# Modulation sums folded into their biases, and a new order around the feed-forward's second chunk, on eight cores

### What is the reference?

```python
mod = t @ Wm + bm
shift_a, scale_a, gate_a, shift_ff, scale_ff, gate_ff = jnp.split(mod, 6, axis=-1)
y_mod = _ln(y) * (1 + scale_a[:, None]) + shift_a[:, None]
...
scale_c, shift_c = jnp.split(t @ Wc + bc, 2, axis=-1)
y_norm = _ln(y) * (1 + scale_c[:, None]) + shift_c[:, None]
y_mod = y_norm * (1 + scale_ff[:, None]) + shift_ff[:, None]
h = jax.nn.gelu(y_mod @ W1 + b1)
ff_y = h @ W2 + b2
...
mods = jax.nn.silu(c) @ adaln_w + adaln_b
x_mod = _rms(x) * (1.0 + scale_msa[:, None, :]) + shift_msa[:, None, :]
```

### What does the change do?

The ones that VectorE added to the scales after each product are added once, by GpSimd, to the bias columns. ScalarE then reads scales and shifts straight from `mods`, and the copies into `scal` go. GpSimd's split of the second weight is cut in a first quarter ahead of the second chunk's root and three after it, and the third chunk's root comes right after them. In TensorE's order the second chunk's transposes come ahead of the fourth hidden pair, in ScalarE's its columns ahead of the fourth gelu, and in VectorE's `part_u(1)` ahead of `part_h(0, 3)`.

```diff
-        scal = sb("scal", [P, 8, KD])
-        SH_A, SC_A, SC_FF, SH_FF, SH_MSA, SC_MSA, SH_MLP, SC_MLP = range(8)
+        scal = sb("scal", [P, 2, KD])
+        SC_FF, SH_FF = (scal[:, i, :] for i in range(2))
...
         mods = sb("mods", [P, 22])
+        SH_A, SC_A, SH_MSA, SC_MSA, SH_MLP, SC_MLP = (mods[:, i:i + KD] for i in (0, 2, 14, 16, 18, 20))
...
@@ -560,6 +561,11 @@
             pool.wait_ge(consts, 7)
             g.memset(half_pi[:, :], float(np.pi / 2)).then_inc(consts, 1)
 
+
+            pool.wait_ge(ld_small, 16)
+            for scales in (bias22[:, 2:4], bias22[:, 8:12], bias22[:, 14:22].rearrange("p (a b c) -> p a b c", a=2, b=2)[:, :, 1, :]):
+                g.tensor_scalar(scales, scales, 1.0, None, AD).then_inc(ones_added, 1)
+
             pre = Steps(pool, pool_pre)
 
             def ts(out, in0, s1, s2, op0, op1=None):
@@ -615,12 +621,16 @@
                 for k in range(lo.shape[1]):
                     for z in range(0, lo.shape[2], BANK):
                         n = slice(z, min(z + BANK, lo.shape[2]))
-                        ins = g.tensor_tensor(out=lo[:, k, n], in0=w[:, k, n], in1=hi[:, k, n].bitcast(F32), op=SU)
-                ins.then_inc(done, 1)
+                        g.tensor_tensor(out=lo[:, k, n], in0=w[:, k, n], in1=hi[:, k, n].bitcast(F32), op=SU).then_inc(done, 1)
+
+            def w2_low(lo, hi):
+
+                four = lambda w: w.rearrange("p (a b) d -> p a (b d)", b=2)[:, lo:hi, :]
+                low_of(four(w2_lo[:, :, :]), four(w_ff2), four(w2_hi[:, :, :]), w2_parted)
 
             rstd("ff", 0)
             pool.wait_ge(w1_high, 1)
-            pool.wait_ge(scal_set, 2)
+            pool.wait_ge(scal_set, 1)
             applied("ff", 0)
             low_of(w1_lo, w_ff1, w1_hi, w1_parted)
 
@@ -642,17 +652,17 @@
                 xx = chunk(c)
                 g.tensor_tensor(out=xx, in0=xx, in1=out_bias[:, 0, :].unsqueeze(1).to_broadcast([P, OT, D]), op=AD).then_inc(x_biased, 1)
 
+            pool.wait_ge(w2_high, 1)
+            w2_low(0, 1)
             rstd("ff", 1)
-            pool.wait_ge(w2_high, 1)
-            pool.wait_ge(xn_ready, OT * (NO["ff", 1] + 1))
-            low_of(w2_lo[:, :, :].rearrange("p (a b) d -> p a (b d)", b=2), w_ff2.rearrange("p (a b) d -> p a (b d)", b=2),
-                   w2_hi[:, :, :].rearrange("p (a b) d -> p a (b d)", b=2), w2_parted)
+            applied("ff", 1)
+            w2_low(1, 4)
+            rstd("ff", 2)
             pool.wait_ge(ld_rows, 16)
             gate_bias(1)
             pool.wait_ge(ld_brow, 16)
             gated_bias(0)
             add_bias(0)
-            rstd("ff", 2)
             applied("ff", 2)
             gate_bias(2)
             gate_bias(3)
@@ -703,8 +713,8 @@
                 g.memset(slot_view(z)[:, :, SLOTS:, :], 1.0).then_inc(tails_set, 1)
             applied("ff", 3)
             add_bias(2)
-            pool.wait_ge(w1_parted, 1)
-            pool.wait_ge(w2_parted, 1)
+            pool.wait_ge(w1_parted, 4)
+            pool.wait_ge(w2_parted, 4)
             pool.wait_ge(h_ready, HP)
             g.memset(v_all[:, :, :, DH:2 * DH], 0.0).then_inc(v_ones_set, 1)
             pool.wait_ge(v_ones_set, 1)
@@ -942,9 +952,8 @@
             pre(v.tensor_copy(TS_, PHI))
             e = ts(PO, PO, R_, 0.5, M, AD, after=e)
             f = tt(a, a, b, SU, after=f)
+            dve.wait_ge(ones_added, 3)
             take_mods(0, 4, FF_OUT, 1)
-            pre(v.tensor_copy(scal[:, SH_A], m2(0)))
-            v.tensor_scalar(scal[:, SC_A], m2(2), 1.0, None, AD).then_inc(scal_set, 1)
             v.scalar_tensor_tensor(out=TC, in0=PHI, scalar=-1.0, in1=PHI, op0=M, op1=ALU.min).then_inc(trig_args, 1)
             e = ts(PO, PO, R_, 1.0, M, AD, after=e)
             f = stt(a, full, PHL, a, M, AD, after=f)
@@ -1025,12 +1034,10 @@
             s5_scan(3)
             norm_apply("ff", 0)
             take_mods(6, 14, P67[:, BANK:], 3)
-            pre(v.tensor_scalar(m2(8), m2(8), 1.0, None, AD))
-
-            stt(scal[:, SC_FF], m2(10), 1.0, m2(8), AD, M)
-            tt(scal[:, SH_FF], m2(12), m2(8), M, after=pre.n - 1)
+
+            tt(scal[:, :, :], mods[:, 10:14].rearrange("p (a k) -> p a k", a=2), m2(8).unsqueeze(1).to_broadcast([P, 2, KD]), M)
             reach(dve, pre_steps, pre.n)
-            v.tensor_tensor(out=scal[:, SH_FF], in0=scal[:, SH_FF], in1=m2(6), op=AD).then_inc(scal_set, 1)
+            v.tensor_tensor(out=SH_FF, in0=SH_FF, in1=m2(6), op=AD).then_inc(scal_set, 1)
             pick(0)
             s5_residual(2)
             pick(2)
@@ -1044,13 +1051,8 @@
             part_h(0, 1)
             part_h(0, 2)
             take_mods(14, 22, FF_OUT, 4)
-            pre(v.tensor_copy(scal[:, SH_MSA], m2(14)))
-            pre(v.tensor_scalar(scal[:, SC_MSA], m2(16), 1.0, None, AD))
-            pre(v.tensor_copy(scal[:, SH_MLP], m2(18)))
-            dve.wait_ge(pre_steps, pre.n)
-            v.tensor_scalar(scal[:, SC_MLP], m2(20), 1.0, None, AD).then_inc(scal_set, 1)
+            part_u(1)
             part_h(0, 3)
-            part_u(1)
             norm_apply("ff", 2)
             refill(3)
 
@@ -1315,7 +1317,7 @@
                     if sc is None:
                         ins = a.activation(dst[:, k, :], src, ACT.Copy)
                     else:
-                        ins = a.activation(dst[:, k, :], src, ACT.Identity, scale=scal[:, sc, k:k + 1], bias=scal[:, sh, k:k + 1])
+                        ins = a.activation(dst[:, k, :], src, ACT.Identity, scale=sc[:, k:k + 1], bias=sh[:, k:k + 1])
                     ins.then_inc(u_ready, 1)
 
             def s5_columns(c):
@@ -1329,7 +1331,7 @@
                 a.activation(spare[:, :, :], x_tok[:, tok(0), :], ACT.Copy, scale=own[:, q:q + 1]).then_inc(spare_set, 1)
 
             act.wait_ge(consts, 8)
-            act.wait_ge(scal_set, 1)
+            act.wait_ge(mods_used, 1)
             s5_columns(0)
             act.wait_ge(trig_args, 1)
             cosine(prm[:, 24:25])
@@ -1372,7 +1374,7 @@
                 a.activation(gate[:, i], bank, ACT.Copy).then_inc(gates_copied, 1)
 
             def ff_columns(c):
-                act.wait_ge(scal_set, 2)
+                act.wait_ge(scal_set, 1)
                 if c == 0:
                     evacuate("ff", c, u_first, SC_FF, SH_FF)
                     return
@@ -1383,7 +1385,7 @@
 
             def k_columns(c):
                 reach(act, kv_ready, 0 if c < 2 else c - 1 + (c - 2 >= OWN_AT))
-                act.wait_ge(scal_set, 3)
+                act.wait_ge(mods_used, 4)
                 evacuate("k", c, u_k[c % 2], SC_MSA, SH_MSA)
 
             def gelu(c, p):
@@ -1457,8 +1459,9 @@
             act.wait_ge(gates_mm, 1)
             gate_in(1, P67[:, D:2 * D])
             mod_rows_of(3, FF_OUT)
-            gelus(0, 2, HP)
+            gelus(0, 2, 3)
             ff_columns(1)
+            gelus(0, 3, HP)
             act.wait_ge(gates_mm, 2)
             gate_in(2, P67[:, 0:D])
             gate_in(3, P67[:, D:2 * D])
@@ -1779,14 +1782,14 @@
             mod_rows(3, FF_OUT, silu_b, [(w_ada, m) for m in (0, 2, 6, 8)])
             hidden_first(2, 3)
             mod_columns(3, FF_OUT)
+            norm_T("ff", 1)
             hidden_first(3, HP)
-            norm_T("ff", 1)
             pe.wait_ge(gates_copied, 1)
             gate_rows(P67[:, 0:D], w_ada, silu_b, 2)
             gate_rows(P67[:, D:2 * D], w_ada, silu_b, 5).then_inc(gates_mm, 1)
-            pe.wait_ge(w1_parted, 1)
+            pe.wait_ge(w1_parted, 4)
             hidden(1, 0, 1)
-            pe.wait_ge(w2_parted, 1)
+            pe.wait_ge(w2_parted, 4)
             ff_out(0, 0)
             ff_out(0, 1)
```

More of the change, by code:

```diff
@@ L286, in build @@
             pre pool_pre act_pre consts pads_set zeros_set v_ones_set rope_args rope_trig rope_w bias_gated x_biased turn_rate turn_sign turn_w turned sizes
-            trig_args trig_done act_silu cond_ready mod_rows_mm mod_rows_in mods_mm mods_used scal_set dgate_ready gate_a_mm gates_mm gates_copied
+            trig_args trig_done act_silu cond_ready mod_rows_mm mod_rows_in mods_mm mods_used ones_added scal_set dgate_ready gate_a_mm gates_mm gates_copied
             gates_done w_gated w1_high w2_high w1_parted w2_parted u_high u_parted h_high h_parted tails_set bneg cw_scales cw_parts cg_ready ddiag_ready decay_ready
@@ L296, in build @@
          pre_steps, pool_pre, act_pre, consts, pads_set, zeros_set, v_ones_set, rope_args, rope_trig, rope_w, bias_gated, x_biased, turn_rate, turn_sign, turn_w, turned, sizes,
-         trig_args, trig_done, act_silu, cond_ready, mod_rows_mm, mod_rows_in, mods_mm, mods_used, scal_set, dgate_ready, gate_a_mm, gates_mm, gates_copied,
+         trig_args, trig_done, act_silu, cond_ready, mod_rows_mm, mod_rows_in, mods_mm, mods_used, ones_added, scal_set, dgate_ready, gate_a_mm, gates_mm, gates_copied,
```

### Where does the old version spend its time?

The page is one execution under the profiler, slowest core; times in us unless marked ns, Lnnn a source line. Parts: engine busy times, 40 slices in busy tenths (PEclk is TensorE's granted clock), DMA queues, the critical chain, the costliest instruction groups (busy, mean ns, idle before and its releaser), DMA issues.

```text
span 221.1 us, 3764 instructions; the slowest of 8 cores (219.4 to 221.1 us)
## 1 busy us (share of the span) xinstructions
PE 198.1 (90%) x1380; PEld 134.7 (61%) x1380; DVE 162.3 (73%) x385; ACT 114.5 (52%) x190; POOL 72.5 (33%) x102
## 2 busy tenths in 40 slices
PE   8787898997699998999796898889999989998995
PEld 3456686775699698699575544334344434534992
DVE  3999989589607588969897989888989888204221
ACT  6155960548107717643885614346575676844120
POOL 3136101959874747326826144106000000001000
PEclk9999999999589999999999999999999999999998
DMA  5999992000000000054037072470000000000001
GB/s 87 283 276 268 364 319 77 4 0 0 3 3 0 0 0 3 0 100 93 0 59 132 4 142 48 127 264 3 1 3 0 1 3 1 4 0 0 3 0 47
DMA packets 19586, 15.04 MB, mean 68 GB/s; under 512 B 13488, under 2 KB 17008, under 8 KB 19568
## 3 DMA queue, kind: packets, MB, share of 16 engines
q1 hardware_dynamic: 19568, 14.80, 25.0%
HBM read 11.38 MB, written 0.26 MB: 53 GB/s over the span
## 4 chain that ended last, share of the span: by engine, by line
issue 29%; DVE 26%; PE 24%; POOL 10%; DMA 7%; ACT 3%; SPq 1%; POOLq 0%; DVEq 0%; ACTq 0%
PE P L1671 5%; DMA s_buf<-in_L_cond_w_w 4%; PE P L1659 4%; POOL s_buf L690 3%; PE P L1688 3%; PE P L1983 3%; DVE h_lo L1011 3%; PE P L1631 2%; DMA x_tok<-in_x 2%; POOL nrm L585 2%; DVE bn L788 2%; POOL s_buf L633 2%; PE P L1972 1%; DVE xn L804 1%; PE P L1977 1%
## 5 line engine op out<-in xcount | busy, mean ns | idle before, releaser
L1186 DVE TENSOR_REDUCE pmax<-P 128x1 f32<-128x512 f32 x64 | 41.7, 687 | 4.5 <-PE P L1825 4.4
L1536 ACT ACTIVATE s_buf<-P 128x1024 f32<-128x1024 f32 x32 | 32.6, 1024 | 15.6 <-PE P L1867 15.3
L585 POOL TENSOR_TENSOR nrm<-nrm,minus_half 128x2 f32<-128x2 f32 x13 | 10.7, 826 | 53.5 <-DVE nrm L784 52.8
L1577 PE MATMUL P<-zeros_bf 128*128 128x512 bf16 x99 | 26.6, 400 | 1.1 <-DVE zeros_bf L884 1.0
L1825 PE MATMUL P<-work,q_st 96*128 96x512 bf16 x64 | 23.4, 384 | 3.3 <-DVE pmax L1186 1.5
L1395 ACT ACTIVATE s_buf<-P,small 128x256 f32<-128x256 f32 x32 | 13.4, 469 | 15.0 <-PE P L1659 6.5
L1879 PE MATMUL P<-s_buf,v_all 128*32 128x256 f32 x256 | 20.2, 391 | 0.1
L1671 PE MATMUL P<-w_hi,h_hi 128*128 128x256 f32 x64 | 19.9, 311 | 0.0
L1867 PE MATMUL P<-q_st,work 98*128 98x256 bf16 x128 | 19.3, 273 | 0.1
L1671 PE MATMUL P<-w_lo,h_hi 128*128 128x256 f32 x64 | 18.8, 293 | 0.0
L1671 PE MATMUL P<-w_hi,h_lo 128*128 128x256 f32 x64 | 18.7, 293 | 0.0
(11 more groups left out here) (236 smaller groups left out, 426.7 us busy)
## 6 DMA issues: line engine op xcount, KB each, us to landing
v_all<-in_L_cond_W SPq DMA_DIRECT2D x2, 1024.0 KB, 16.7
work<-in_L_cond_adaln_w SPq DMA_DIRECT2D x1, 1536.0 KB, 20.4
s_buf<-in_L_cond_w_w SPq DMA_DIRECT2D x2, 640.0 KB, 8.1
work<-in_L_cond_Wm SPq DMA_DIRECT2D x1, 768.0 KB, 10.4
w_qkv<-in_L_cond_qkv_w SPq DMA_DIRECT2D x1, 768.0 KB, 11.7
s_buf<-in_L_cond_w_w SPq DMA_DIRECT2D x1, 704.0 KB, 5.5
x_tok<-in_x SPq DMA_DIRECT2D x2, 256.0 KB, 6.9
work<-in_L_cond_Wm SPq DMA_DIRECT2D x1, 512.0 KB, 6.3
```

The source lines that it names most:

```text
L585: g.tensor_tensor(out=nrm[:, z, 2, :], in0=nrm[:, z, 1, :], in1=minus_half[:, 0:OT], op=ALU.pow).then_inc(rstd_ready, 1)
L1186: v.tensor_reduce(out=pmax[:, m, hd, t, half:half + 1], in_=bank, axis=AX.X, op=ALU.max).then_inc(bank_used, 1)
L1536: a.activation(probs[:, b % (PV_LAG + 1), :], (P01, P23)[b % 2][:, :], ACT.Exp).then_inc(p_ready, 1)
L1577: mm(bank, zeros_bf[:, :], zeros_bf[:, :].unsqueeze(1).to_broadcast([P, BANK // P, P]), start=True, stop=True)
```

### What were the times without the change?

| | us |
|---|---|
| time, median of 3 runs (range) | 221.89 (221.84 to 222.16) |
| profiled execution, its own time | 222.87 |
| its span on the slowest core | 221.1 |
| spans of the 8 cores | 219.4 to 221.1 |
| TensorE busy (products) | 198.1 (90%) |
| VectorE busy | 162.3 (73%) |
| ScalarE busy | 114.5 (52%) |
| GpSimd busy | 72.5 (33%) |
| mean granted TensorE clock of the slowest core | 0.981 |

### Did it help?

The edit saved 1.7% of the run time.

| | kernel before | changed kernel |
|---|---|---|
| time, median of undisturbed runs | 222.18 | 218.31 |
| ratio, 95% interval | | 0.9831 (0.9811 to 0.9851) |
| profiled execution, its own time | 222.87 | 218.58 |
| spans of the 8 cores | 219.4 to 221.1 | 214.6 to 216.8 |
| TensorE, VectorE, ScalarE, GpSimd busy | 198.1, 162.3, 114.5, 72.5 | 196.6, 163.2, 115.1, 73.8 |

Applied to 222.18 us the ratio gives 218.4 us, 3.8 us less. Three of the changed kernel's six runs were disturbed (228.8 to 231.2 us, with a low clock on two cores of one die), and such runs of every kernel are left out of all comparisons.

The account below looks back on a forecast made before the run. The prediction took TensorE's wait for u_lo, the second chunk's low part, to bound the stretch. It summed 3.3 + 2.5 + 0.2 - 1.0 = 5.0 us, giving 216.9 us, range 215.0 to 219.4 us.

Parts of the forecast that it names:

- The end of u_lo: Second chunk's low part on VectorE: u_hi near 52.2 us, GpSimd free near 53.4, u_lo ends near 54.0, 3.3 us sooner.
- The clock: TensorE behind the wait for u_lo: clock stays full, 5.1 us at half clock is work of about 2.5, giving 2.5 us.
- what the copies cost: VectorE between mods and h_lo: copies and sums of the modulation, part of its work before u_lo, are gone; no separate size.
- The quarter ahead of the root: Way to slower: the split's quarter holds up VectorE, root and second norm by up to 1.46 us; 222.9 us, slower 0.04.
- The 0.2 us put down for fewer small VectorE operations: Earlier in the kernel on VectorE: fewer small operations, estimated to give 0.2 us.
- The 1.0 us held back for the later chain: Later chain of VectorE, ScalarE and GpSimd: may not pass on 1.0 us of the gain, so that was taken off.

### Why the prediction held, and where its steps did not

The forecast was 216.9 us, 5.0 us less than before, and the time came to 218.4 us, 3.8 us less.

**Main cause.** TensorE waited for u_lo, the low part of the second chunk's input. VectorE delivered it late because its operations on two SBUF operands, and small copies too, last at least until the GpSimd operation beside them ends, above all GpSimd's splits of the second weight. The changed kernel has u_lo 3.2 us sooner on five cores and 2.0 us on three (9.77 and 10.90 instead of 12.94 us, counted on each core from the start of x_own, the sum that VectorE makes ahead of the second chunk's norm). On core 5, the slowest, it ends at 54.13 instead of 56.36 us, TensorE's stop falls from 2.44 to 0.90 us, and the granted clock stays at 1.00, the level of 2.4 GHz, where it had been 0.50, 1.2 GHz, for over 5 us. The new order does this without the fold of the ones into the biases, with which the kernel took 218.4 us and without it 217.6 us. GpSimd's order is a large part of it: the order on TensorE, ScalarE and VectorE alone, with GpSimd's as before and no fold, gave 220.2 us; u_lo ended at 55.59 us on core 5 and the clock fell on four of the eight cores. With the fold and these three orders, but GpSimd's as before, it was 219.36 us (one run), with the clock full on all cores.

**The end of u_lo.** The step said 54.0 us, for u_hi near 52.2 us and the end of the third split near 53.4 us. On core 5 they were 54.13, 51.13 and 53.58 us. That the first agrees so well is in part luck. The forecast was made in the times of core 7, which came to x_own 0.9 us later than core 5 (44.33 and 43.41 us in the kernel before). From there it puts u_lo's end at 9.7 us; measured were 9.8 us on five cores, and 10.9 us on cores 4, 5 and 7, where the collision told below occurred. So the step is right where there is no collision, 3.2 us for the 3.3 us forecast, and 2.0 us with it.

**The clock.** The step said 2.5 us. With 11 products on zeros in TensorE's wait and nothing else changed, the clock stayed full on all eight cores, the attention's first products started 2.3 us sooner on core 5 and the kernel took 1.4 us less (ratio 0.9936, 0.9921 to 0.9952). The term is sized right for the slowest cores; on five of the eight the half clock lasted less long, and there it was worth 1.5 us (28.3 and 26.8 us from x_own to the attention). What is missing at the end comes from a second fall: on two cores of that run the clock fell again at 115 to 125 us, they ended 0.6 to 0.9 us behind the six others, and the slowest core sets the time. In the changed kernel too the slowest core has a new dip, 0.67 at 115 to 120 us, and that part of its chain, from 114.33 to 125.41 us, takes 0.6 us more than before (118.58 to 129.02 us). The forecast had no such term, and why some cores fall there and others do not stays open. The Trainium skill (TensorE: Matmul & The Clock Gate, What's actually happening) has a throttled state at 1.2 GHz and a full one at 2.4 GHz; the trace agrees, as stretches of 1 us in this dip read 1.00, 0.85, 0.50, 0.50, 0.50, 0.95 and 1.00, and 0.67 is the mean of the first five.

**The step that failed: what the copies cost.** The forecast had the copies and sums of the modulation as part of what had held u_lo back. Put back into the changed kernel they cost the kernel nothing, 217.6 us beside 218.4 us: the first of them waits 1.05 us for the third split, and u_lo then takes 0.69 us instead of waiting for the same split itself (1.57 us). They cost u_lo 0.4 us (10.2 us from x_own beside 9.8 us), and at the end of the cores about 0.1 us is left of it. They cost more only with GpSimd's old order, where a fourth split stands in the way: with the orders of the three other engines new, the kernel took 220.2 us with the copies and 219.36 us (one run) without. The fold does give 2.0 us alone (220.4 us), and nothing that can be seen on top of the orders.

**The quarter ahead of the root.** The prediction named this as the way to slower, with up to 1.46 us for one split. It happened, on cores 4, 5 and 7: x_own took 1.89 instead of 0.75 us, as the quarter of the split stood in its way. It did not bring back the stop or the half clock, but the slowest core sets the time, and the three cores' spans are 215.9 to 216.8 us beside 214.6 to 215.1 us for the other five. Counted from x_own to the end of the core it costs 1.0 to 1.1 us (172.8 and 172.9 us on cores 4 and 7, 171.8 to 171.9 us on the five), and on core 5 the dip of the clock adds 0.7 us. The collision alone is thus nearly as large as the 1.2 us by which the gain falls short of 5.0 us; no run took it alone away with all else kept. It came with the fold: x_own's recorded start is about 0.16 us ahead of the quarter's with the copies back, where all eight cores took 0.75 us, and 0.07 to 0.08 us without them.

**The small terms.** The 0.2 us put down for fewer small VectorE operations were there and may be more: over the eight cores x_own starts at 43.05 us in the mean instead of 43.79 us, at 43.05 to 43.28 us in the four kernels with the fold and at 43.45 to 43.79 us in the five without it. The 1.0 us held back for the later chain was meant for something else than the collision. On core 1, free of it, 5.9 us at the attention's first products became 5.4 us in the span, so that chain kept 0.5 us.

**What was not in the sum.** The third root's early place. With GpSimd's whole order put back the kernel took 219.36 us (one run), as GpSimd's queue then ends so late that TensorE waits 1.64 us for the first key norm. With the quarter alone put back behind the second chunk's root, and the third root kept early, it took 218.9 us and this wait was 0.92 us. Between these two the third root's place is about 0.5 us; without it so much would have been lost to a wait that the kernel before did not have.

Left open: whether the change without the fold is really faster than the change, since the two intervals (0.9756 to 0.9820 and 0.9811 to 0.9851) overlap.

### What carries over to other kernels?

Small operations that stand beside another engine's long ones are not worth their own length: look whether they sit in a wait for the end of such an operation, for then removing them only hands the wait to the next operation. Order what GpSimd does so that none of its long operations is under way when VectorE reaches the work that TensorE waits for, and compare this core by core, since less than a tenth of a microsecond decided who came first here and the slowest core sets the time. Count each core's times from an event of its own, and look at the granted clock of all cores: the same stop cost some cores their full clock and others not. When one engine is made faster, look at the roots and small sums at the end of the slowest queue, which can become the next wait.

### What did the runs show of the hardware?

- A copy of 128x2 elements on VectorE takes 0.17 us when no split is under way and 1.05 to 1.25 us beside one, and a 128x512 subtraction 0.69 us or up to 1.78 us: a tiny operation waits as a large one does, until the split is over.
- It goes the other way too: GpSimd's root of 128x2 elements takes 0.69 us alone and 1.14 us beside VectorE's h_lo (46.95 us in the changed kernel).
- The same stop does not cost every core its clock. Two stops of 1.0 us within 3 us were followed by 0.50 on five of eight cores and by 1.00 on three (the fold alone), one stop of 2.6 us by 0.50 on four and 1.00 on four (the orders of three engines alone), and one stop of 1.04 us with one of 2.44 us behind it by 0.50 on all eight (the kernel before). Behind one stop of 0.55 to 1.0 us (the change, with and without the fold) all eight stayed at 1.00.
- Of a VectorE operation and a split that start within 0.08 us of each other, either can be the one that waits: 1.89 us for the one or 1.81 instead of 1.26 us for the other, on different cores of one run.
